# Expert stage: a unit's result is finished within the next unit, and GpSimd sends and fetches in fours around a wait

### What is the reference?

```python
logits = x @ gate_w + gate_b
probs = softmax(logits); idx = argmax(probs); prb = probs[idx]
pos = position of the token in its expert's queue; kept = pos < C
hmid = relu(einsum('ecd,edf->ecf', buf, w1) + b1)     # D 256 -> F 1024
ybuf = einsum('ecf,efd->ecd', hmid, w2) + b2          # F 1024 -> D 256
y = ybuf[idx, pos] * (prb * kept)
y = nan_to_num(y, nan=0.0, posinf=10000.0, neginf=-10000.0)
x = x + y
```

### What does the change do?

VectorE no longer finishes unit u's result at the end of unit u. `finish_previous(u)` finishes the result of unit u-1 within unit u, behind `hlo`, `lower` and `normalise`, always over four parts, and ahead of the wait for unit u's second product; after the last unit a final call finishes the last result. GpSimd's unit now first waits for the second `first_done` of the unit and for all gathers issued so far, then scatters four parts of the result of unit u-2, waits until they have landed, and then gathers for unit u+3. Parts that a half unit lacks get a token beyond the bounds (`nobody`), which the scatter skips. The split of weights waits for `second_done` of the expert before. `yo`, `token`, `y` and parts of `keep` and `own` are set at the start. The seeds of the semaphores follow. The tiles `nobody` (16 bytes in each partition) and `h_place` (64 bytes) shift the tiles declared after them.

```diff
--- before.py
+++ after.py
@@ -986,10 +986,12 @@
     x1 = sb("u_x1", [P, SUB, D], F32)
     keep = sb("keep", [P, KEEP, SUB, D], F32)
     token = sb("u_token", [P, SUB], I32)
+    nobody = sb("nobody", [P, SUB], I32)
     hn = sb("hn", [P, SUB, D], F32)
     xhi = sb("xhi", [P, KD, UNIT], F32R)
     xlo = sb("xlo", [P, KD, UNIT], F32R)
     hm = sb("hm", [P, KF, UNIT], F32)
+    sb("h_place", [P, 16], F32)
     hhi = sb("hhi", [P, KF, UNIT], F32R)
     hlo = sb("hlo", [P, KF, UNIT], F32R)
     ex = sb("ex", [P, SUB, E], F32)
@@ -1031,8 +1033,9 @@
     kept = sem("u_kept")
     scales_ready = sem("scales_ready")
     step = sem("u_step")
-    SEED = dict(y_clear=1, kept=1, prob_ready=1, hid_ready=KF, y_read=1, y_ready=KEEP,
-                split=2)
+    SEED = dict(y_clear=1, kept=1, prob_ready=1, hid_ready=KF, y_read=1, y_ready=KEEP - 1,
+                split=2, step=1)
+    NOBODY = 1 << 20
 
     w1_at = lambda w, b, k, f: w[:, b, k * F + f * P:k * F + (f + 1) * P]
     w2_at = lambda w, b, f: w[:, b, WF + f * D:WF + (f + 1) * D]
@@ -1116,7 +1119,6 @@
                                               ALU.subtract)
                 last.then_inc(split, 1)
 
-            pool.sem_inc(y_clear, SEED["y_clear"])
             pool.sem_inc(split, SEED["split"])
             pool.memset(x1[:], 0.0).then_inc(x1_clear, 1)
             pool.wait_ge(x1_clear, 1)
@@ -1137,10 +1139,26 @@
                 gather(first)
             load_weights(1)
 
+            def send_second_last(u, subs):
+
+                pool.wait_ge(y_ready, u + SEED["y_ready"])
+                pool.nop(nofuse=True)
+                for s in range(subs):
+                    pool.indirect_dma_start(
+                        out=out[:, :], out_offset=bass.IndirectOffsetOnAxis(ap=token[:, s:s + 1], axis=0),
+                        in_=yo[:, s, :], in_offset=None, bounds_check=N - 1, oob_is_err=False,
+                    ).then_inc(y_sent, 16 * SUB // subs)
+                pool.wait_ge(y_sent, 16 * SUB * (u + 1))
+                pool.nop(nofuse=True)
+                pool.sem_inc(y_clear, 1)
+
             def expert(e, buf, begin, end):
 
 
                 if not (isinstance(e, int) and e == E - 1):
+                    if not (isinstance(e, int) and e == 0):
+                        pool.wait_ge(second_done, begin)
+                        pool.nop(nofuse=True)
                     split_weights(e + 1, 1 - buf)
                 if not (isinstance(e, int) and e >= E - 2):
                     pool.wait_ge(split, 2 * (e + 2))
@@ -1148,21 +1166,19 @@
                     load_weights(e + 2)
 
                 def unit(u, subs):
+
+                    pool.wait_ge(first_done, KF * u + 2)
+                    pool.nop(nofuse=True)
+                    pool.wait_ge(gathered, 16 * SUB * (u + LEAD))
+                    pool.nop(nofuse=True)
+                    send_second_last(u, SUB)
                     gather(u + LEAD)
-                    pool.wait_ge(y_ready, u + 1 + SEED["y_ready"])
-                    pool.nop(nofuse=True)
-                    for s in range(subs):
-                        pool.indirect_dma_start(
-                            out=out[:, :], out_offset=bass.IndirectOffsetOnAxis(ap=token[:, s:s + 1], axis=0),
-                            in_=yo[:, s, :], in_offset=None, bounds_check=N - 1, oob_is_err=False,
-                        ).then_inc(y_sent, 16 * SUB // subs)
-                    pool.wait_ge(y_sent, 16 * SUB * (u + 1))
-                    pool.nop(nofuse=True)
-                    pool.sem_inc(y_clear, 1)
 
                 units(pool, e, begin, end, unit)
             experts(pool, expert)
             last_unit = pool.value_load(first_unit[0:1, E:E + 1], min_val=E, max_val=E * (UMAX + 1))
+            send_second_last(last_unit, SUB)
+            send_second_last(last_unit + 1, SUB // 2)
             pool.wait_ge(gathered, 16 * SUB * (last_unit + LEAD))
             pool.nop(nofuse=True)
 
@@ -1176,7 +1192,7 @@
 
                 act.wait_ge(gathered, 16 * SUB * (u + 1))
                 if not isinstance(u, int):
-                    act.wait_ge(y_ready, u + (1 - KEEP + SEED["y_ready"]))
+                    act.wait_ge(y_ready, u + (2 - KEEP + SEED["y_ready"]))
                     act.nop(nofuse=True)
                 act.activation(own[:, u % KEEP], rec[:], ACT.Copy)
                 act.activation(keep[:, u % KEEP], x1[:], ACT.Copy).then_inc(kept, 1)
@@ -1217,8 +1233,7 @@
 
         @block.vector
         def _(v):
-            for name, s in (("hid_ready", hid_ready), ("prob_ready", prob_ready), ("y_read", y_read),
-                            ("y_ready", y_ready)):
+            for name, s in (("hid_ready", hid_ready), ("prob_ready", prob_ready), ("y_read", y_read)):
                 v.sem_inc(s, SEED[name])
             PER = 6
 
@@ -1241,6 +1256,25 @@
                 v.wait_ge(xhi_ready, u + 1)
                 v.tensor_tensor(xlo[:], ps_T[:], xhi[:].bitcast(F32), ALU.subtract).then_inc(x_ready, 1)
 
+            def finish_previous(u, c, subs):
+
+                used = slice(0, subs)
+                old = (u + (KEEP - 1)) % KEEP
+                v.wait_ge(step, u * PER + SEED["step"])
+                v.tensor_scalar(finite[:, used], y[:, used], 0.0, 0.0, ALU.mult, ALU.is_equal)
+                v.tensor_scalar(low[:, used], y[:, used], 0.0, -HUGE, ALU.is_lt, ALU.mult).then_inc(step, c.inc())
+
+                v.wait_ge(y_clear, u + SEED["y_clear"])
+                v.tensor_copy(token[:], own[:, old, :, TOKEN].bitcast(I32))
+                v.tensor_scalar(yo[:, used], y[:, used], 0.0, HUGE, ALU.is_gt, ALU.mult).then_inc(step, c.inc())
+                v.wait_ge(step, c.now())
+                v.tensor_tensor(yo[:, used], yo[:, used], low[:, used], ALU.add).then_inc(step, c.inc())
+                v.wait_ge(step, c.now())
+                v.nop(nofuse=True)
+                v.copy_predicated(yo[:, used], finite[:, used], y[:, used]).then_inc(step, c.inc())
+                v.wait_ge(step, c.now())
+                v.tensor_tensor(yo[:, used], yo[:, used], keep[:, old, used], ALU.add).then_inc(y_ready, 1)
+
             def expert(e, buf, begin, end):
                 v.tensor_copy(b2e[:], b2b[:, bass.ds(e, 1), :].rearrange("p o d -> p (o d)")).then_inc(b2_own, 1)
                 v.wait_ge(b2_own, e + 1)
@@ -1248,7 +1282,7 @@
 
                 def unit(u, subs):
                     cols = slice(0, subs * P)
-                    c = Count(u * PER)
+                    c = Count(u * PER + SEED["step"])
                     for f in range(KF):
                         v.wait_ge(hhi_ready, KF * u + (f + 1))
                         v.tensor_tensor(hlo[:, f, cols], hm[:, f, cols], hhi[:, f, cols].bitcast(F32), ALU.subtract)\
@@ -1257,38 +1291,33 @@
                     v.wait_ge(ex_ready, u + 1)
                     v.tensor_reduce(total[:], ex[:], AX.X, ALU.add).then_inc(step, c.inc())
                     lower(u + 1)
-                    normalise(u + 2)
                     v.wait_ge(step, c.now())
                     v.reciprocal(prob[:], total[:]).then_inc(prob_ready, 1)
+                    normalise(u + 2)
+                    finish_previous(u, c, SUB)
 
                     v.wait_ge(second_done, u + 1)
-                    used = slice(0, subs)
                     for s in range(subs):
                         last = v.tensor_tensor(y[:, s, :], ps_Y[:, s, 0:D], b2e[:], ALU.add)
                     last.then_inc(y_read, 1)
+
+                    if subs < SUB:
+                        v.tensor_copy(own[:, u % KEEP, subs:SUB, TOKEN].bitcast(I32), nobody[:, subs:SUB])
                     v.wait_ge(prob_ready, u + 1 + SEED["prob_ready"])
                     v.wait_ge(y_read, u + 1 + SEED["y_read"])
                     for s in range(subs):
                         last = v.tensor_scalar(y[:, s, :], y[:, s, :], prob[:, s:s + 1], None, ALU.mult)
                     last.then_inc(step, c.inc())
-                    v.wait_ge(step, c.now())
-
-                    v.tensor_scalar(finite[:, used], y[:, used], 0.0, 0.0, ALU.mult, ALU.is_equal)
-                    v.tensor_scalar(low[:, used], y[:, used], 0.0, -HUGE, ALU.is_lt, ALU.mult).then_inc(step, c.inc())
-
-                    v.wait_ge(y_clear, u + SEED["y_clear"])
-                    v.tensor_copy(token[:], own[:, u % KEEP, :, TOKEN].bitcast(I32))
-                    v.tensor_scalar(yo[:, used], y[:, used], 0.0, HUGE, ALU.is_gt, ALU.mult).then_inc(step, c.inc())
-                    v.wait_ge(step, c.now())
-                    v.tensor_tensor(yo[:, used], yo[:, used], low[:, used], ALU.add).then_inc(step, c.inc())
-                    v.wait_ge(step, c.now())
-                    v.nop(nofuse=True)
-                    v.copy_predicated(yo[:, used], finite[:, used], y[:, used]).then_inc(step, c.inc())
-                    v.wait_ge(step, c.now())
```

(11 more changed lines are left out.)

### Where does the old version spend its time?

One profiled execution on the slowest core, in us unless ns is written; L12 is line 12 of the kernel. 1 busy time (PEld: TensorE's weight loads), 2 busy tenths in 40 slices (PEclk: granted clock), 3 DMA queues, 4 the chain that ended last, 5 costly groups with the idle time before them and its releaser, 6 DMA issues.

```text
span 3454.5 us, 63008 instructions
## 1 busy us (share of the span) xinstructions
PE 2960.0 (86%) x19982; PEld 2715.5 (79%) x19983; DVE 2205.0 (64%) x5550; ACT 1628.2 (47%) x2915; POOL 1882.0 (54%) x1680
## 2 busy tenths in 40 slices
PE   4733233299999994999999999999999999999997
PEld 4733233299999994898989899889889898998887
DVE  7943344366656652767677666776766777667766
ACT  3412122155555552555555555555555555555553
POOL 7788888656665664545435343635434353345333
PEclk9866566655555556999999999999999999999999
DMA  9644443466566542211212111211211121111111
GB/s 377 182 76 75 69 84 54 114 246 217 198 205 213 204 146 61 68 44 55 61 39 69 45 48 41 70 42 38 74 43 50 41 68 45 48 41 46 41 47 46
DMA packets 182243, 322.03 MB, mean 93 GB/s; under 512 B 97649, under 2 KB 124348, under 8 KB 166256
## 3 DMA queue, kind: packets, MB, share of 16 engines
q0 software_dynamic: 89696, 146.98, 16.7%
q1 hardware_dynamic: 92288, 172.66, 14.6%
q10 hardware_dynamic: 144, 1.05, 0.1%
HBM read 186.52 MB, written 138.79 MB: 94 GB/s over the span
## 4 chain that ended last, share of the span: by engine, by line
PE 57%; DVE 3%; issue 1%; POOL 0%; DMA 0%; DVEq 0%; SPq 0%; ACT 0%; POOLq 0%
PE u_Y L1342 28%; PE u_H L1328 26%; PE u_T L1310 2%; DVE y L1272 0%; DVE y L1267 0%; DVE yo L1286 0%; DVE yo L1283 0%; DVE low L1277 0%; DVE yo L1281 0%; POOL out_x L1155 0%; DVE hlo L1254 0%; POOL u_x L1130 0%; DMA u_x<-out_x,u_rec 0%; DVE yo L1288 0%; DVEq L1253 0%
## 5 line engine op out<-in xcount | busy, mean ns | idle before, releaser
L1155 POOL DMA_INDIRECT out_x<-yo,u_token x348 | 435.0, 1250 | 762.2 <-DVE yo L1288 665.4
L1342 PE MATMUL u_Y<-whi,hhi 128*128 128x256 f32 x2784 | 790.9, 284 | 21.8 <-DVE hlo L1254 21.8
L1205 ACT ACTIVATE hm<-u_H,b1e 128x512 f32<-128x512 f32 (+1 forms) x736 | 489.0, 664 | 650.1 <-PE u_H L1328 624.4
L1342 PE MATMUL u_Y<-wlo,hhi 128*128 128x256 f32 x2784 | 782.3, 281 | 0.0
L1342 PE MATMUL u_Y<-whi,hlo 128*128 128x256 f32 x2784 | 781.5, 281 | 0.0
L1130 POOL DMA_INDIRECT u_x<-out_x,u_rec x380 | 396.5, 1043 | 366.5 <-issue 331.5
L1328 PE MATMUL u_H<-xhi,whi 128*128 128x512 f32 (+1 forms) x1472 | 571.2, 388 | 9.5 <-issue 9.5
L1328 PE MATMUL u_H<-xlo,whi 128*128 128x512 f32 (+1 forms) x1472 | 564.5, 383 | 0.0
L1328 PE MATMUL u_H<-xhi,wlo 128*128 128x512 f32 (+1 forms) x1472 | 564.1, 383 | 0.0
L1342 PEld LDWEIGHTS u_Y<-whi,hhi 128*128 128x128 f32 x2784 | 528.6, 190 | 24.5 <-DVE hlo L1254 24.5
L1342 PEld LDWEIGHTS u_Y<-wlo,hhi 128*128 128x128 f32 x2784 | 528.6, 190 | 0.0
(11 more groups left out here) (152 smaller groups left out, 4557.3 us busy)
## 6 DMA issues: line engine op xcount, KB each, us to landing
x<-in_x SPq DMA_DIRECT2D x49, 1024.0 KB, 8.4
out_x<-x SPq DMA_DIRECT2D x49, 1024.0 KB, 4.9
agg<-zeros SPq DMA_DIRECT2D x25, 1024.0 KB, 22.4
at<-agg SPq DMA_DIRECT2D x49, 512.0 KB, 5.7
raw<-in_L_ffn_w POOLq DMA_DIRECT2D x14, 1024.0 KB
src_row<-in_src SPq DMA_DIRECT2D x25, 512.0 KB, 4.4
slots<-rec,slot_i POOLq DMA_INDIRECT x392, 2.7
u_x<-out_x,u_rec POOLq DMA_INDIRECT x380
```

The lines of the kernel that those rows point to most:

```text
L1155: pool.indirect_dma_start(out=out[:, :], out_offset=bass.IndirectOffsetOnAxis(ap=token[:, s:s + 1], axis=0), in_=yo[:, s, :], in_offset=No ...
L1205: act.activation(hm[:, f, cols], ps_H[:, f % 2, cols], ACT.Relu, bias=b1e[:, f:f + 1])\
L1342: last = pe.matmul(ps_Y[:, s, 0:D], a[:, f, rows], w2_at(w, buf, f), start=(f == 0 and j == 0), stop=(f == KF - 1 and j == 2))
```

### How long did it take before?

| | |
|---|---|
| median of 3 runs | 3453.43 us (3452.77 to 3453.48) |
| the profiled execution's own time | 3456.16 us |
| its span in the profile | 3454.5 us |
| TensorE (PE) busy | 2960.0 us, 86% |
| VectorE (DVE) busy | 2205.0 us, 64% |
| ScalarE (ACT) busy | 1628.2 us, 47% |
| GpSimd (POOL) busy | 1882.0 us, 54% |
| PE in the chain that ended last | 57% |

### Faster or slower?

New time over old: 1.0042, so close to no change.

| | before | after |
|---|---|---|
| median | 3452.10 us (8 runs, 3449.58 to 3456.59) | 3466.59 us (8 runs, 3462.45 to 3473.49) |
| ratio | | 1.0042, 95% interval 1.0031 to 1.0053 |
| the profiled execution's own time and span | 3456.16 and 3454.5 us | 3463.46 and 3461.8 us |
| VectorE busy | 2205.0 us | 2315.3 us |
| GpSimd busy | 1882.0 us | 1930.4 us |

What follows compares the result with a forecast made beforehand. TensorE was taken to set the pace in the expert stage, losing time at each expert's first half unit. 3453 - 30 saved + 73 lost over seven splits = 3496 us; predicted 3495 us, range 3440 to 3525 us.

Steps and rivals of the forecast that it cites:

- The shifted addresses as worth nothing: Operand addresses moved by the new tiles: claimed to change nothing, since the trace shows one even matmul pace.
- The saving at half units: Each expert's first half unit: finishing no longer delays the first `hlo`, saving some 30 us over eight experts.
- all ten waits of 21.8 us: TensorE's waits for a late first `hlo`, placed at each expert's first half unit, 21.8 us in all.
- its price of 3.7 us each: Saving at each expert's first half unit, for eight experts, from moving finishing from ahead of the next `hlo`.
- VectorE held up behind the split of the weights: Experts' starts: finishing waits for a scatter behind the weight split, stalling TensorE; some 73 us over seven splits.
- the forecast wait: Expert's first unit: finishing waits for the late scatter; TensorE stalls about 7 us, 8.5 us with the clock.
- The alternative: Experts' starts: GpSimd splits early enough, no longer awaiting the late result, leaving 3424 us; faster overall was given 0.2.

### Why the forecast had the right side and the wrong size

The forecast was 3495 us, a loss of some 42 us, as the sum of three terms: 30 us saved at the first half units, 73 us lost at the starts of experts, nothing for the addresses that two small new tiles shift (by the sum 3496 us). The kernel took 3466.6 us against 3452.1 us.

- **The shifted addresses as worth nothing: this step failed, and it is the main cause of the small loss.** With the two small tiles alone added to the kernel before, the time fell from 3453.99 to 3423.70 us; with the new order alone and all operands at their old addresses it rose to 3497.81 us. So the change is a loss of 43.8 us from the order of the work, masked by a gain of 30.3 us from where the split operands lie. The forecast had reasoned that the trace before shows one even matmul pace. From unit to unit it does, 233.3 ns for 512 columns and 116.7 ns for 256 in nearly every full unit; but an even pace says only that nothing disturbs it from time to time. It can't show that the pace is the best one: at the new places it is 226.7 ns for 512 columns, and a full unit takes 22.69 or 23.09 us in place of 23.27 us, also without a gap and at the same granted clock of 1.00. Looked at one matmul at a time, the trace before even had a sign of it: from 2522.28 us on the 256-column matmuls start 113 to 120 ns after one another, 23 of 95 of them 120 ns; in the changed kernel from 2516.15 us on, nearly all start after 113 or 114 ns. That the places set this is shown by the runs; why they do stays open.
- **The saving at half units: right.** A full unit's result is no longer finished before the next unit's first `hlo`. With the old places kept, the 17 intervals that touch half units fell from 326.6 to 302.9 us, 23.7 us. They hold seven of the eight first half units, for which the forecast comes to 26 us; the eighth lies in the stretch at the end. The forecast had read all ten waits of 21.8 us as lying at first half units; eight do, 15.7 us, and its price of 3.7 us each fits those.
- **VectorE held up behind the split of the weights: right for the first expert, mostly another path at the others.** The forecast was that finishing waits for a scatter that GpSimd issues only after some 19 us of splitting and loading, so that the next unit's `hlo` comes late: 73 us in seven experts, 13 us of them in the first. With the old places kept, the first three units of the first expert grew by 10.9 us, and there it went as forecast: VectorE stood 24.9 us for the scatter. The intervals at the starts of experts 2 to 7 grew by 50.0 us, but only 6.3 us of that lie in the second interval of an expert, where the forecast wait can act. The other 43.7 us lie in the first, ahead of it. There the new order starts the split 4 to 11 us after the expert's first `u_H` matmul, where it was 11 to 15 us, and so puts it beside `hlo`: eight `hlo` took 11.3 to 13.2 us for 4.9 us, `xlo` comes behind them, and TensorE, which needs both, fell behind. This the forecast didn't see, and it may have hidden part of the wait that was forecast. So 61 us against 73 us is near for a reason that is mostly not the forecast one. With the split cut to an eighth from the third expert on, the changed kernel fell by 46.6 us to 3420.0 us, which shows the split as the cause of both at the starts of experts 2 to 7; that of the first expert was left whole.
- **The end and the beginning: left out.** With the old places kept, the end, from the last transposes on, is 3.9 us longer, the saving at the eighth half unit already taken off. In the changed kernel VectorE stands 5.35 us at the last result's `u_token`, until the scatter of the result before it has landed. The beginning, with the new memsets on VectorE, came out later by 1.7 to 4.0 us; the run with only the two tiles added shows 3.9 us there too, so the memsets are not shown to be the cause.

```profile
3446.37 0.45 DVE L1265 TENSOR_SCALAR low<-y 128x512 f32<-128x512 f32 x1
3452.17 0.17 DVE L1268 COPY u_token<-own_rec 128x4 int32 x1 [5.35 <-POOLq L1152]
```

(DVE timeline of the changed kernel: start, duration, line, and in brackets the idle time before it.) The terms for the order alone come to 43 us in the forecast and to 43.8 us on the chip, which is luck in good part: the loss at the experts' starts was 12 us smaller than forecast and came mostly by another path, the saving was some 6 us smaller with the eighth half unit left aside, and the end and the beginning made up for the difference.

The alternative was that GpSimd gets through the split early enough, so that only the saving remains: 3424 us. GpSimd does start the split earlier within an expert's first unit than before, but the four scatters are behind it, and the earlier start is what brings it beside `hlo`. The short split, at 3420.0 us, is no proof of that way: 30.3 us of its gain are the shifted addresses.

### What carries over to other kernels?

A diff that changes a schedule and also declares a tile changes two things; time each alone before either is believed, because here they were -30.3 and +43.8 us and hid each other. Where an engine is busy without a gap, ask also how fast each of its instructions goes: x operands moved by 32 bytes and h operands by 96 gave back 1.6% of a unit (22.89 us on average for 23.27) that no wait showed, while moving both by 32 bytes gave back nothing. And when a result is finished later, look at what its buffers now wait for in the unusual stretch (the start of an expert, the very end), not only in the steady one, where the finishing fitted well. Work that is moved on one engine also gets new neighbours on the others: the split, started earlier, met VectorE's `hlo`, and both slowed.

### What did the runs show of the hardware that had not been expected?

In these runs TensorE's pace at a granted clock of 1.00 went by where the float32r activation operands, and the tiles that moved with them, start in SBUF. The combinations (offset of `xhi` and of `hhi` within 128 bytes; time of the 48 matmuls of 512 columns and the 96 of 256 columns of a unit, from the PE timelines):

| x offset | h offset | `u_H` phase | `u_Y` phase | order | time |
|---|---|---|---|---|---|
| 96 | 96 | 11.20 us | 11.29 us | old | 3452.1 us |
| 96 | 96 | 11.19 us | 11.29 us | new | 3497.8 us |
| 0 | 0 | 10.91 us | 11.60 us | old | 3455.6 us |
| 96 | 64 | 11.21 us | 10.99 us | old | 3429.5 us |
| 0 | 96 | 10.92 us | 11.34 and 11.48 us | old | 3441.9 us |
| 0 | 64 | 10.91 us | 10.98 and 11.39 us | old, new | 3423.7, 3466.6 us |

`xhi` and `xlo` are the moving operands of `u_H`, `hhi` and `hlo` the stationary ones of `u_Y`. What in the memory or the engine makes the difference, why 0 is good for x and bad for h, and why some combinations alternate from unit to unit, is open: other distances changed along with the offsets (`hn` and `hm` moved with x, the tiles behind h with h), and only these places were tried.
